# The last feed-forward stage of a four-layer image network: tokens laid into expert slots in DRAM, each expert run on its own slots

## The edit

Only the last stage is changed. It leaves `moe` and gets a function of its own, `capacity_moe`, in three blocks. The first makes the gates as before, turns the normalized tokens to rows (token on the partition), ranks each token within its expert with two matmuls and eight short scans, clears a table of 8 x 1280 rows in DRAM, and scatters the tokens into it with 64 indirect transfers of 128 rows; a token beyond the capacity is given an index outside the table. The second runs expert by expert over its 1280 rows, in spans of 512, 512 and 256: rows in, turned to columns, first layer, bias and ReLU, second layer, bias, turned back, rows out to a second table. The third gathers one row for each token with 64 indirect transfers, multiplies it by the gate, cleans it, turns it and adds it to the activations, in 8 groups of 1024 tokens. In `moe` the branches for the kind "first" are gone, and nothing else; the other stages run as they did.

```diff
-            hot3 = sc("hot3", [P, TILES, 3, E]) if kind == "first" else None
-            hotT = sc("hotT", [R, TOKENS]) if kind == "first" else None
-            zero = sc("zero", [R, 1]) if kind == "first" else None
...
-                            dve.tensor_copy(g16[:, g * BLK:(g + 1) * BLK], gT[:, g * BLK:(g + 1) * BLK])
-                    if kind == "first":
-
-                        capacity = float(-(-5 * TOKENS // (4 * E)))
-                        link(dve.memset(zero[:, :], 0.0))
-                        dve.wait_ge(copied, 2 * BLOCKS)
-                        link(dve.tensor_tensor_scan(hotT[:, :], hotT[:, :], zero[:, :].broadcast_to([R, TOKENS]), 0.0, ALU.add, ALU.add))
-                        link(dve.scalar_tensor_tensor(gT[:, :], hotT[:, :], capacity, gT[:, :], ALU.is_le, ALU.mult))
-                        dve.tensor_copy(g16[:, :], gT[:, :])
-
...
-                        if kind == "first":
-
-                            link = Link(dve, ychain, n * 7, apart=True)
-                            y = y_bank[h][:, :]
-                            clean, tested, other = [f[:, :] for f in fix]
-                            dve.wait_ge(added, n + 2)
-                            link(dve.tensor_copy(other, y))
-                            link(dve.tensor_tensor(tested, other, other, ALU.is_equal))
-                            link(dve.tensor_scalar(other, y, -1e4, 1e4, ALU.max, ALU.min))
-                            link(dve.memset(clean, 0.0))
-                            link(dve.copy_predicated(clean, tested.bitcast(U32), other))
-                            link(dve.tensor_scalar(tested, y, 0.0, 0.0, ALU.mult, ALU.is_equal))
-                            link(dve.copy_predicated(clean, tested.bitcast(U32), y))
-                            dve.tensor_tensor(blk, blk, clean, ALU.add).then_inc(added, 1)
-                            continue
                         if kind == "norm2":
...
+def capacity_moe(K, tag, E, F, names):
+    nc, a = K.nc, K.a
+    C = F // P
+    CAP = -(-5 * TOKENS // (4 * E))
+    GROUP = 8
+    w1d, b1d, w2d, b2d, gwd, gbd = [a[n] for n in names]
+    s = lambda n: K.sem(f"{tag}_{n}")
+    slots_in = nc.dram_tensor(f"{tag}_slots_in", (E * CAP, P), FP32, kind="Internal").ap()
+    slots_out = nc.dram_tensor(f"{tag}_slots_out", (E * CAP, P), FP32, kind="Internal").ap()
+    with ExitStack() as ctx:
...
+            with nc.Block() as block:
+                @block.sync
+                def _(sp):
+                    sp.dma_start(gw[:, :], gwd).then_inc(gate_w_in, 16)
+                    sp.dma_start(gb[:, :], gbd).then_inc(consts_in, 16)
+                    sp.dma_start(idx[:, :, :], a[f"index{E}"]).then_inc(consts_in, 16)
+                    sp.dma_start(below[:, :], a["strictly_below"]).then_inc(consts_in, 16)
+                    sp.wait_ge(zero_made, 1)
+                    sp.dma_start(slots_in.rearrange("(p n r) d -> p n (r d)", p=P, n=GROUP),
+                                 blank[:, :].unsqueeze(1).broadcast_to([P, GROUP, E * CAP // GROUP])).then_inc(cleared, 16)
+                    sp.dma_start(w1[:, :, :], w1d.rearrange("e d f -> d e f")).then_inc(weights_in, 16)
+                    sp.dma_start(w2[:, :, :], w2d.rearrange("e (c f) d -> f (e c) d", f=P)).then_inc(weights_in, 16)
+                    sp.dma_start(b1[:, :], b1d).then_inc(weights_in, 16)
+                    sp.dma_start(b2[:, :], b2d.rearrange("e d -> d e"), allow_slow_non_contiguous=True).then_inc(weights_in, 16)
+                @block.gpsimd
+                def _(pool):
+                    pool.memset(blank[:, :], 0.0).then_inc(zero_made, 1)
+                    pool.wait_ge(cleared, 16)
+                    pool.wait_ge(slots_known, 1)
+                    pool.wait_ge(tok_out, BLOCKS)
+                    pool.nop(nofuse=True)
+                    for t in range(TILES):
+                        pool.indirect_dma_start(out=slots_in, out_offset=bass.IndirectOffsetOnAxis(ap=put_at[:, t:t + 1], axis=0),
+                                                in_=tok[:, t, :], in_offset=None, bounds_check=E * CAP - 1, oob_is_err=False).then_inc(placed, 16)
+                    pool.wait_ge(placed, 16 * TILES)
+                @block.tensor
+                def _(pe):
+                    pe.wait_ge(gate_w_in, 16)
+                    for t in range(TILES):
+                        last = pe.matmul(logit_bank[:, t * E:(t + 1) * E], K.pad[:, t * P:(t + 1) * P], gw[:, :], start=True, stop=True)
+                    last.then_inc(logits, 1)
+                    for g in range(BLOCKS):
+                        if g >= 2:
+                            pe.wait_ge(tok_out, g - 1)
+                        for t in range(4):
+                            at = (4 * g + t) * P
+                            last = pe.transpose(tok_bank[g % 2][:, t * P:(t + 1) * P], K.pad[:, at:at + P], K.ident[:, :])
+                        last.then_inc(tok_turned, 1)
+                    pe.wait_ge(consts_in, 48)
+                    pe.wait_ge(hot_ready, 1)
+                    flat = hot[:, :, :].rearrange("p t e -> p (t e)")
+                    pe.matmul(rank_bank[:, 0:TILES * E], below[:, :], flat, start=True, stop=True)
+                    pe.matmul(total_bank[:, 0:TILES * E], ones[:, :], flat, start=True, stop=True).then_inc(ranked, 1)
+                @block.scalar
+                def _(act):
+                    act.wait_ge(shifted, 1)
+                    act.activation(p[:, :, :], tmp[:, :, :], ACT.Exp).then_inc(exped, 1)
+                    for g in range(BLOCKS):
+                        act.wait_ge(tok_turned, g + 1)
+                        act.copy(tok[:, 4 * g:4 * g + 4, :].rearrange("p t d -> p (t d)"), tok_bank[g % 2][:, :]).then_inc(tok_out, 1)
+                @block.vector
+                def _(dve):
+                    link = Link(dve, chain)
+                    v3 = lambda t: t[:, :, :]
+                    dve.memset(ones[:, :], 1.0)
+                    link(dve.memset(none[:, :], 0.0))
+                    dve.wait_ge(consts_in, 48)
+                    dve.wait_ge(logits, 1)
+                    link(dve.tensor_tensor(v3(L), by_tile(logit_bank), gb[:, :].unsqueeze(1).broadcast_to([P, TILES, E]), ALU.add))
+                    link(dve.tensor_reduce(m1[:, :], v3(L), AX.X, ALU.max))
+                    dve.tensor_tensor(tmp[:, :, :], v3(L), wide(m1), ALU.subtract).then_inc(shifted, 1)
+                    dve.wait_ge(exped, 1)
+                    link(dve.tensor_reduce(den[:, :], v3(p), AX.X, ALU.add))
+                    link(dve.reciprocal(den[:, :], den[:, :]))
+                    link(dve.tensor_tensor(v3(p), v3(p), wide(den), ALU.mult))
+                    link(dve.tensor_reduce(m1[:, :], v3(p), AX.X, ALU.max))
+                    first_match(dve, link, v3(hot), v3(p), m1[:, :], v3(idx), v3(tmp), m[:, :])
+                    dve.sem_inc(hot_ready, 1)
+                    dve.wait_ge(ranked, 1)
+                    totals = by_tile(total_bank)
+                    for e in range(E):
+                        last = dve.tensor_tensor_scan(before[:, :, e], totals[:, :, e], none[:, :], 0.0, ALU.add, ALU.add)
+                    link(last)
+                    link(dve.tensor_tensor(v3(before), v3(before), totals, ALU.subtract))
+                    link(dve.tensor_tensor(v3(pos), v3(before), by_tile(rank_bank), ALU.add))
+                    link(dve.tensor_tensor(v3(pos), v3(pos), v3(hot), ALU.mult))
+                    link(dve.tensor_reduce(place[:, :], v3(pos), AX.X, ALU.add))
+                    dve.tensor_scalar(base[:, :], m[:, :], 64.0, float(CAP), ALU.add, ALU.mult)
+                    link(dve.tensor_scalar(over[:, :], place[:, :], float(CAP), float(SCAT_SKIP), ALU.is_ge, ALU.mult))
+                    link(dve.tensor_tensor(over[:, :], over[:, :], place[:, :], ALU.add))
+                    dve.tensor_tensor(put_at[:, :], over[:, :], base[:, :], ALU.add).then_inc(slots_known, 1)
+                    dve.scalar_tensor_tensor(gate[:, :], place[:, :], float(CAP), m1[:, :], ALU.is_lt, ALU.mult)
+                    dve.scalar_tensor_tensor(back_at[:, :], place[:, :], float(CAP - 1), base[:, :], ALU.min, ALU.add)
+        with ExitStack() as inner:
+            sc = lambda n, shape: inner.enter_context(nc.sbuf_tensor(f"{tag}_{n}", shape, FP32))
+            SPANS = [(0, 4), (4, 4), (8, CAP // P - 8)]
+            S = len(SPANS)
+            N = E * S
+            xe = [sc(f"xe{j}", [P, CAP // P, P]) for j in range(2)]
+            xT = [sc(f"xT{j}", [P, BLK]) for j in range(2)]
+            hid = [sc(f"hid{j}", [P, C, BLK]) for j in range(2)]
+            ycm = [sc(f"ycm{j}", [P, BLK]) for j in range(2)]
+            yrow = [sc(f"yrow{j}", [P, BLK]) for j in range(4)]
+            x_in, stored = [s(f"x_in{j}") for j in range(2)], [s(f"stored{j}") for j in range(4)]
+            t_made, t_out, h_made, acted, y_made, y_out, u_made, u_out = [
```

(184 more changed lines are left out.)

46 lines of the change are left out of this document (33 added, 13 removed).

## The program it belongs to

```python
def _L3_ffn_ref(h, gate_w, gate_b, w1, b1, w2, b2):
    CAPACITY_FACTOR = 1.25
    B, L, D = h.shape                      # 8, 1024, 128
    E = gate_w.shape[1]                    # 8
    T = B * L
    C = max(1, math.ceil(CAPACITY_FACTOR * T / E))
    x = h.reshape(T, D)
    probs = jax.nn.softmax(x @ gate_w + gate_b, axis=-1)
    idx = jnp.argmax(probs, axis=-1)
    prb = jnp.take_along_axis(probs, idx[:, None], axis=1)[:, 0]
    one_hot = jax.nn.one_hot(idx, E, dtype=jnp.float32)
    pos = (jnp.cumsum(one_hot, axis=0) * one_hot).sum(-1).astype(jnp.int32) - 1
    kept = pos < C
    pos_safe = jnp.where(kept, pos, C)
    buf = jnp.zeros((E, C, D), dtype=h.dtype).at[idx, pos_safe].set(x, mode='drop')
    hmid = jax.nn.relu(jnp.einsum('ecd,edf->ecf', buf, w1) + b1[:, None, :])
    ybuf = jnp.einsum('ecf,efd->ecd', hmid, w2) + b2[:, None, :]
    pos_g = jnp.minimum(pos, C - 1)
    y_tok = ybuf[idx, pos_g] * (prb * kept)[:, None]
    y = y_tok.reshape(B, L, D)
    return jnp.nan_to_num(y, nan=0.0, posinf=10000.0, neginf=-10000.0)
...
t = t + _L3_ffn_ref(_ln_t(t), ...)
```

## The kernel as it stood

| | before |
|---|---|
| time, median of 3 | 12108.84 us (12103.84 to 12109.01) |
| profiled execution: its time, its span | 12108.48 us, 12106.4 us |
| mean granted TensorE clock over the span | 0.767 of full speed |
| busy share of the span | PE 58%, DVE 56%, POOL 45%, ACT 29%, PEld 25% |

### Profiler output for the unedited kernel

How to read it: one execution, slowest core, us unless ns; L and a number is a source line. 1 busy time by engine, 2 the same in 40 slices (tenths; PEclk the granted TensorE clock), 3 DMA queues, 4 the chain that set the end, 5 groups by cost and what they waited for, 6 DMA issues and landing times. The chain is left out here.

```text
span 12106.4 us, 75390 instructions
## 1 busy us (share of the span) xinstructions
PE 7058.5 (58%) x17502; PEld 3047.6 (25%) x17502; DVE 6801.6 (56%) x6952; ACT 3527.2 (29%) x6016; POOL 5505.2 (45%) x3419
## 2 busy tenths in 40 slices
PE   4333699511110000002978888888888788987998
PEld 1222333211110000001323333333333333333333
DVE  4665433388893111122378888888888886323443
ACT  2333332000000000001355545545554453212333
POOL 3444100000057677743078888888888885000000
PEclk6666699755555555556889889899898998997999
DMA  3444100420001122100033333333333331000000
GB/s 117 142 143 142 40 0 2 109 102 0 0 3 7 19 20 19 12 18 11 2 85 85 89 88 86 88 88 88 87 90 87 89 86 55 2 2 15 0 0 14
DMA packets 378844, 645.68 MB, mean 53 GB/s; under 512 B 83136, under 2 KB 152252, under 8 KB 377052
## 3 DMA queue, kind: packets, MB, share of 16 engines
q1 hardware_dynamic: 289084, 476.47, 13.5%
q0 software_dynamic: 89376, 165.16, 6.6%
HBM read 540.07 MB, written 100.81 MB: 53 GB/s over the span
## 5 line engine op out<-in xcount | busy, mean ns | idle before, releaser
L972 POOL TENSOR_TENSOR l2c_state<-l2c_dtx,l2c_b_all 128x1024 f32<-128x1024 f32 x1024 | 2386.5, 2353 | 550.9 <-PE banks L1039 454.2
L1039 PE MATMUL banks<-l2c_state,identity 128*128 128x512 f32 x4096 | 2170.5, 667 | 224.7 <-DVE l2c_state L1274 152.9
L1554 POOL DMA_INDIRECT gatg_rows<-gat_node_rows,gatg_idx x1152 | 1320.5, 1146 | 386.2 <-issue 386.2
L1308 DVE TENSOR_TENSOR_SCAN l2c_state<-banks,l2c_state 128x512 f32<-128x512 f32 x1024 | 1219.3, 1213 | 448.3 <-ACT banks L1206 394.6
L1206 ACT ACTIVATE banks<-l2c_dt,l2c_decay_rate 128x512 f32<-128x512 f32 x2048 | 1327.0, 684 | 239.3 <-DVE l2c_state L1308 232.3
L1308 DVE TENSOR_TENSOR_SCAN l2c_state<-banks,l2c_carry,l2c_state 128x512 f32<-128x512 f32 x1024 | 1251.3, 1265 | 61.6 <-ACT banks L1206 61.4
L1039 PEld LDWEIGHTS banks<-l2c_state,identity 128*128 128x128 f32 x4096 | 854.2, 214 | 1354.9 <-issue 1087.0
L1274 DVE TENSOR_TENSOR l2c_state<-l2c_state,banks 128x1024 f32<-128x1024 f32 x704 | 842.4, 1197 | 200.8 <-PE banks L1057 200.0
L1887 PE MATMUL banks<-identity,gat_runs 128*20 128x128 f32 x128 | 16.4, 298 | 1590.1 <-PEq L1756 1590.1
L356 POOL DMA_INDIRECT l0c_rows<-l0c_table,l0c_idx x576 | 545.5, 947 | 635.1 <-DVE l0c_sums L538 408.8
L981 POOL TENSOR_TENSOR l2c_state<-l2c_state,l2c_c_all 128x1024 f32<-128x1024 f32 x320 | 752.1, 2350 | 107.7 <-DVE l2c_carry L1265 107.7
(11 more groups left out here) (527 smaller groups left out, 10814.0 us busy)
## 6 DMA issues: line engine op xcount, KB each, us to landing
l2c_b_all<-l2c_rows SPq DMA_DIRECT2D x1024, 256.0 KB, 3.3
l2c_c_all<-l2c_rows SPq DMA_DIRECT2D x320, 256.0 KB, 4.4
gat_edge_rows<-gatg_rows SPq DMA_DIRECT2D x1, 49152.0 KB
gatg_rows<-gat_node_rows,gatg_idx POOLq DMA_INDIRECT x1152
l0c_table<-l0c_tok SPq DMA_DIRECT2D x256, 64.0 KB
gat_edge_rows<-gate_out SPq DMA_DIRECT2D x9, 1536.0 KB
l0c_rows<-l0c_table,l0c_idx POOLq DMA_INDIRECT x576
gat_dst_at_start<-gatg_rows SPq DMA_DIRECT2D x1, 8192.0 KB
```

The source lines that it names most:

```text
L972: pool.tensor_tensor(st[k % RING][:, :, :], dtx[c][:, :, :], both(b_all[k % B_SLOTS]), ALU.mult).then_inc(fed, 1)
L1039: last = pe.matmul(y_bank[h][:, :], K.ident[:, :], st[k % RING][:, h, :], start=(d == 0 and k % D_STATE == 0), stop=(k % D_STATE == D_STAT ...
L1308: dve.tensor_tensor_scan(st[k % RING][:, h, :], decay[k % 2][:, h, :], st[k % RING][:, h, :], initial, ALU.mult, ALU.add).then_inc(scanned, 1)
L1554: pool.indirect_dma_start(out=self.rows[j][:, f, :, :].rearrange("p a b -> p (a b)"), out_offset=None, in_=self.node_rows, in_offset=bass. ...
```

## A guess before measuring

TensorE's matmuls in the last expert loop were taken to set the pace. From slots known at 10991 us, 86 + 10 + 200 + 10 + 80 + 16 + 15 gave 11408, plus 20 unseen 11428 us, range 11375 to 11520.

## Timing with the edit

Change in run time: -6.3%.

| | before | after |
|---|---|---|
| time, median | 12106.32 us (8 runs) | 11347.56 us (11337.49 to 11357.32, 8 runs) |
| ratio after to before | | 0.9373, 95% interval 0.9363 to 0.9383 |
| span of the profiled execution | 12106.4 us | 11344.6 us |
| mean granted TensorE clock over the span | 0.767 | 0.748 |

First the head of the page of the kernel after (busy us, share of the span, instructions).

The account below looks back on a forecast made before the run.

Parts of the forecast that it names:

- expert loop: Both layers over the slots, expert by expert: 200 us, with matmuls about 145 and turned tiles about 30.
- 0.88 us a matmul: Price of one 512-column matmul in the expert layers, read from six passes in 2.63 us of the old loop.
- slots known: End of gates and ranking, when every token's slot is known: put at 10991 us, tile turns, ranking and clearing hidden.
- scatter: 64 indirect transfers of tokens into the slots, a new serial piece: 86 us, from 62.9 + 23.5.
- to the loop: Between scatter and expert loop, barrier and first load: 10 us.
- to the gather: Between expert loop and gather: 10 us.
- gather: 64 indirect transfers back to the tokens, a new serial piece: 80 us, from 60.4 + 19.2.
- last group: Behind the last gather, one group's weighing, cleaning, turning and adding: an estimated 16 us.
- output: Final stores at the kernel's end: 15 us.
- for what I do not see: Allowance added to the sum of the whole kernel for unseen costs: some 20 us.
- The way to a slower kernel: Scatter and gather: 128 transfers at 7 us each, 896 instead of 166 us, kernel about 12,160 us; chance of slower 0.01.

## Review

### Why the prediction was right in its direction and main cause, and its time 80 us too high

**The main cause is the number of matmuls.** The old kernel sent all 8192 tokens through all eight experts, 1024 matmuls of 512 columns; with 1280 slots for each expert 160 remain, and the expert loop fell from 1061 us to 159. With the old kernel cut to 160 matmuls, and with them the ReLU and the gating of the steps left out, but its order and its cleaning kept, it took 11311.5 us, 799 us less than before: as much as the whole change brings (759 us) and more. Without gates and cleaning but with all 1024 matmuls it took 11945.6 us, 165 us less, and the loop still 900 us; so the gates and the cleaning can account for about a fifth of the gain, and the rest went with the matmuls. The prediction had the loop as what bounds, TensorE's matmuls as its work and their number right. Its price of 0.88 us a matmul was slightly high: the six passes in 2.63 us that it was read from hold a wait of 0.06 us for VectorE's last gated slice, at a granted clock of 1.00. Without the gates the same six passes take 2.57 us, 0.857 us a matmul. The Trainium skill, page FP8 and Floating Point Precision, section TensorE Precision Notes, puts true FP32 at four passes through the array. At 2.4 GHz and a column a cycle that would be 512 x 4 / 2.4 = 853 ns, an estimate from the page; the trace agrees, as the chain's two recorded passes took 0.86 us.

**The part that failed is the sum's sizes**, above all three terms that were too high: the expert loop (200 us, measured 159), the moment at which every token's slot is known and the scatter can start (10991 us, measured 10961) and an allowance of 20 us for nothing that was seen. The gather was too low (80 us, measured 99), as it was taken to run undisturbed. All terms:

| step | predicted, us | measured, us | difference |
|---|---|---|---|
| slots known | at 10991 | at 10961 | -30 |
| scatter | 86 | 82 | -4 |
| to the loop | 10 | 11.5 | +2 |
| expert loop | 200 | 159 | -41 |
| to the gather | 10 | 4 | -6 |
| gather | 80 | 99 | +19 |
| last group | 16 | 14 | -2 |
| output | 15 | 13.7, and 3 from span to time | +2 |
| "for what I do not see" | 20 | nothing | -20 |

- *The expert loop, 200 us.* Its matmuls were put at 145 us (160 x 0.88 would have been 141), its turned tiles at 30 and the edges of the pipeline at 25. All three were high. Run twice, the loop costs 155.2 us more, which is its steady price with the engine busy in every window at clock 1.00. Of it 160 x 0.857 = 137 us are the matmuls, so some 18 us are left for 160 turned tiles, 0.11 us each and not 0.18: the row that gave 0.18 was of a stage in which TensorE mostly waited and the granted clock was 0.53 to 0.57, about half of the loop's. Filling, draining and the slow start together are 159.3 - 155.2 = 4 us. The next span's tiles are turned while ScalarE still works on this one.
- *The known slots, 10991 us.* The prediction gave no working for this time. The gate matmuls ended at 10948.3 us before, so 43 us were left for what follows them; in the kernel after it was 22 us (10939.8 to the first scatter at 10961.6), 21 us less, and the stage began 8.5 us earlier, which is the spread of the unchanged stages. That clearing the slots and loading the weights would hide was right: the DMA engines moved 193 and 200 GB/s in the windows from 10900 to 10950 us, and what released the first scatter was VectorE's last index. The turned tiles did not hide altogether. The two matmuls that rank the tokens stand behind all 64 of them on TensorE, and VectorE, done with its masks at 10948.4 us, sat idle until these had ended:

```profile
L830 PE MATMUL banks<-identity,normed 128*128 128x128 f32 x64 | 11.8, 345 | 2.3 <-ACT l3f_tok L844 1.7
L868 DVE TENSOR_TENSOR_SCAN l3f_before<-banks,l3f_none 128x64 f32<-128x64 f32 x8 | 1.6, 267 | 7.1 <-PE banks L836 7.1
```

  Some 5 of these 7.1 us passed before the ranking matmuls began.
- *The gather, 80 us.* It was priced from a stage in which nothing ran beside it. Here VectorE cleans the earlier groups at the same time, and three gathers in a group take about 1.8 us instead of 0.94. With the cleaning held back all 64 took 79.9 us, the predicted price. The Trainium skill, page SBUF — State Buffer, section "Who interferes with whom", calls the port pair that VectorE shares with GpSimd "an exclusive lock"; the trace agrees as far as it goes: of the 21 long gathers 20 started inside a tensor_tensor or a copy_predicated out of SBUF and ended 0.78 to 0.93 us after it, and gathers started inside an addition that read PSUM were not held. The trace of the kernel before had this price already, in an earlier stage that gathers beside VectorE; the mean there is 1146 ns, and while VectorE ran tensor_tensors of 2.29 us out of SBUF a gather took 3.03 us and ended some 0.8 us after them:

```profile
L1554 POOL DMA_INDIRECT gatg_rows<-gat_node_rows,gatg_idx x1152 | 1320.5, 1146 | 386.2 <-issue 386.2
```

- *The allowance of 20 us* stood for nothing measured, and it alone takes the forecast from 11408 to 11428. With it gone and the loop at 175 us (its matmuls and turned tiles, no edges) the forecast would have been 11383 us, and a range as wide around it would have held the time.

**The way to a slower kernel, each indirect transfer waiting for the landing of the one before,** did not come about. Undisturbed they follow each other every 1.27 us (scatter) and 1.25 us (gather), as the rows of the earlier stages said. But they are a large cost: with direct transfers in their place the kernel took 11239.8 us, and the two blocks took 112 us less, more than two thirds of the 159 us of the expert loop.

### What to carry to other kernels

Where tokens are routed, count the columns that the matmul engine streams for nothing: cutting a full loop from 1061 to 159 us paid for 180 us of indirect transfers five times over. Price a pipelined loop by the busiest engine alone, with a few us for its edges, and take an engine's price from rows in which that engine was full and at the clock that it will have; leave out allowances that no row carries. Price an indirect transfer by the piece (1.25 us for 128 rows here), and look in the trace for gathers that already run beside the same engine: here VectorE's work made them 1.8 us instead of 0.94.

### What the runs showed of the hardware that was not expected

- An indirect transfer of 128 rows took GpSimd 0.94 to 0.98 us (medians) plus 0.30 us or a little more to the next, whether a row had 16 bytes or 2 KB in the earlier stages or 512 bytes here, while the DMA engines stood at a share of 0.14 to 0.16 in the scatter and the gather. A direct one of 1024 rows took 0.88 to 0.91 us.
- Gathers started while VectorE ran a tensor_tensor or a copy_predicated out of SBUF ended 0.78 to 0.93 us after that instruction, up to 1.93 us in all. In the kernel after, 21 of 64 gathers took 1.75 us or more and cost 19 us together. In two cases a tensor_scalar out of SBUF held a gather up too (1.20 us); an addition with one input in PSUM held none.
- In the kernel before, TensorE stood idle for 3.9 us at the border of each block. In the first microseconds behind that gap the granted clock was 0.59 after the first block (3.3 us) and 0.50 after the second (3.8 us), and the next matmul took 1.57 and 2.08 us in the chain instead of 0.86. With the stall gone the windows of the loop show 1.00 instead of 0.96.
